# Second attention block: an extra 224-column TensorE product per group, ahead of the wait for the first norm's rows

### What is the reference?

```python
h = _layernorm(x, p['n1g'], p['n1b'])            # first norm
xw = _window_partition(h)                        # windows of 49 tokens
qkv = xw @ p['qkv_w'].T + p['qkv_b']
attn = softmax(q * SCALE @ k^T + bias + mask)
o = (attn @ v) @ p['proj_w'].T + p['proj_b']
x = shortcut + _window_reverse(o)
y = _layernorm(x, p['n2g'], p['n2b'])            # second norm
return x + gelu(y @ p['w1'].T + p['b1']) @ p['w2'].T + p['b2']
```

### What was edited?

For k = 1, `pe_xt` first issues one product of the identity with the first 224 columns of `w_up`, into the unused columns of `ps_o`. Nothing reads the result and no semaphore is set by it. In TensorE's list it stands behind the transposes of `pe_xt2` and ahead of the two waits of `pe_xt`.

```diff
+        def pe_idle(pe):
+
+            nc.tensor.matmul(ps_o[:, PAIRS * NH * HV:], ident[:, :], w_up[:, 0:512 - PAIRS * NH * HV], start=True, stop=True)
+
         def pe_xt(pe, group):
             g = group.g
+            if k:
+                pe_idle(pe)
             pe.wait_ge(norms["ln1"]["chain"].sem, g * LN_N + LN_N)
             after(pe, v_ready, g)
```

### Where does the old version spend its time?

One profiled execution on the slowest core, in us unless ns is written; L12 is line 12 of the kernel. 1 busy time (PEld: TensorE's weight loads), 2 busy tenths in 40 slices (PEclk: granted clock), 3 DMA queues, 4 the chain that ended last, 5 costly groups with the idle time before them and its releaser, 6 DMA issues. The chain is left out here.

```text
span 10963.8 us, 241090 instructions
## 1 busy us (share of the span) xinstructions
PE 8929.7 (81%) x81570; PEld 6020.6 (55%) x81570; DVE 6057.1 (55%) x17569; ACT 3575.2 (33%) x6611; POOL 4409.4 (40%) x7166
## 2 busy tenths in 40 slices
PE   7999999996888888885899799799799588898400
PEld 5666666664555555553566566566566366454200
DVE  7888888875666666664333333333333277455322
ACT  4555555553555555553111111111111022222100
POOL 4655566554555555542100110100110067555655
PEclk9999999997999999997999899999999878678755
DMA  0000000000000000000000000000000011547699
GB/s 7 12 13 13 12 11 12 13 14 12 15 15 15 15 15 15 15 16 14 2 2 2 3 2 2 3 2 2 2 2 2 6 48 45 32 37 38 51 49 59
DMA packets 428784, 176.45 MB, mean 16 GB/s; under 512 B 367831, under 2 KB 407451, under 8 KB 428315
## 3 DMA queue, kind: packets, MB, share of 16 engines
q0 software_dynamic: 28928, 29.68, 9.1%
q1 hardware_dynamic: 398716, 139.05, 5.1%
q10 hardware_dynamic: 672, 0.80, 0.0%
HBM read 100.33 MB, written 94.77 MB: 18 GB/s over the span
## 5 line engine op out<-in xcount | busy, mean ns | idle before, releaser
L644 POOL TENSOR_SCALAR k_rows<-kt,head_mask 64x196 f32<-64x196 f32 x3840 | 1691.5, 457 | 1288.0 <-ACT kt L522 1235.8
L569 DVE TENSOR_REDUCE row_max<-bank 128x8 f32<-128x392 f32 x1024 | 577.0, 563 | 971.7 <-PE bank L448 960.1
L532 ACT COPY probs_t<-bank 128x512 f32<-128x512 f32 x1024 | 599.5, 585 | 1405.4 <-PE bank L459 1381.3
L448 PE MATMUL bank<-k_rows,q_rows 128*64 128x392 f32 x3840 | 1004.9, 548 | 4.8 <-POOL k_rows L644 4.5
L472 PE MATMUL bank<-v_blk,probs_t 128*64 128x18 f32 x16384 | 924.2, 214 | 1.7 <-DVE oa L595 1.7
L472 PEld LDWEIGHTS bank<-v_blk,probs_t 128*64 128x64 f32 x16384 | 821.7, 137 | 168.8 <-issue 160.3
L1518 POOL TENSOR_SCALAR f_d_ends<-f_dps,f_cnow 128x64 f32<-128x64 f32 x56 | 23.9, 442 | 1951.6 <-DVE f_dps L1432 1951.6
L368 POOL TENSOR_TENSOR ln_rstd<-ln_var,neghalf 128x4 f32<-128x4 f32 x512 | 519.3, 1014 | 575.3 <-DVE ln_var L345 575.3
L2069 POOL DMA_INDIRECT e_rows<-sorted_rows,e_index x512 | 542.7, 1060 | 389.8 <-DVE e_index L2061 246.7
L459 PE MATMUL bank<-ident,probs 128*128 128x128 f32 x4096 | 635.7, 278 | 63.2 <-ACT probs L526 62.9
L572 DVE TENSOR_TENSOR probs<-bank,row_max 128x392 f32<-128x392 f32 x1024 | 582.2, 569 | 106.5 <-DVE row_max L569 0.5
(11 more groups left out here) (395 smaller groups left out, 18409.2 us busy)
## 6 DMA issues: line engine op xcount, KB each, us to landing
answers<-e_res SPq DMA_DIRECT2D x128, 128.0 KB, 3.2
first<-xo SPq DMA_DIRECT2D x256, 49.0 KB
xa<-shifted_in SPq DMA_DIRECT2D x256, 49.0 KB
second<-xo SPq DMA_DIRECT2D x256, 49.0 KB
r_xg<-x_tokens SPq DMA_DIRECT2D x49, 256.0 KB, 2.8
sorted_rows<-r_packed SPq DMA_DIRECT2D x49, 256.0 KB, 2.1
c_xg<-x_tokens SPq DMA_DIRECT2D x49, 256.0 KB, 15.3
out<-c_res SPq DMA_DIRECT2D x49, 256.0 KB, 25.0
```

Of the source, the lines that this page charges most:

```text
L448: i = nc.tensor.matmul(ps_s[p % 2][HALF * half:HALF * half + HALF, 0:KEYS], q_rows[:, u, w, :], rows_of(group)[:, u, w, :, :].rearrange("p ...
L532: nc.scalar.copy(probs_t[:, p % 2, :, :].rearrange("p a b -> p (a b)"), ps_pt[p % 2][:, :]).then_inc(pt_ready, 1)
L569: nc.vector.tensor_reduce(row_max[:, p % 2, :], s, AX.X, ALU.max).then_inc(max_ready, 1)
L644: i = nc.gpsimd.tensor_scalar(rows_of(group)[0:C, u, windows, h, :], src_k, head_mask[:, h:h + 1], 1.0, ALU.mult, ALU.mult)
```

### How long did it take before?

| what | value |
|---|---|
| median of 3 runs | 10978.01 us (10937.3 to 10985.17) |
| the profiled execution, its span | 10965.54 us, 10963.8 us |
| TensorE matmul busy | 8929.7 us (81%) |
| VectorE busy | 6057.1 us (55%) |
| GpSimd busy | 4409.4 us (40%) |
| ScalarE busy | 3575.2 us (33%) |
| TensorE, 2700 to 2800 us (second block) | 89.52 of 100 us busy, granted clock 0.93 |

### What was predicted before the run?

It took the second block's group, 20.15 us, as a loop of VectorE work, then TensorE work. 10978 us before, plus 48 us for the product and 20 us for clock falls, gave 11046 us, range 10890 to 11085 us.

### Faster or slower?

The edit cost 0.76% of the run time.

With the change the kernel took 11043.95 us in the median (five runs, 11028.92 to 11080.82), against 10966.41 us for the kernel before: ratio 1.0076, 95% interval 1.0051 to 1.0102. That is 77.5 us slower between the medians.

What follows compares the result with a forecast made beforehand.

Steps and rivals of the forecast that it cites:

- The product does not fill the idle time: TensorE's list, second block: the product stands behind the second norm's transposes, so it misses the 1.88 us idle time and lengthens the loop.
- 0.38 us of own time, 48 us in all: TensorE half of the second block's loop: the 224-column product adds 0.38 us a group, 48 us over 128 groups.
- two passes for a product: TensorE: a product of 512 columns was said to take 1.02 us in two passes with their fill.
- its upper bound: TensorE: 1.02 us for a product of 512 columns bounds the product of 224 columns by 0.45 us.
- A tenth more groups with a fall, 20 us: TensorE's clock, second block: the longer loop makes a tenth more groups meet a half-clock fall, at 1.5 us each, 20 us.
- four groups in five: Second block before the change: mean clock 0.93 means about 2.8 us a group at half clock, so about four in five meet falls.
- The other side: Work right behind TensorE's idle time keeps the clock up: 150 us back against 48, about 10876 us; faster by over 0.5%: 0.25.

### Why the forecast of a slowdown was right, and where its sum was short

The main cause is the place of the product in TensorE's list. It stands behind the second norm's transposes, and so behind the wait in which TensorE idles; every group's loop through TensorE got longer by the product, and with it 21 more groups met a fall of the clock to half, which lasts 3.4 us and costs 1.6 us of a group. In the trace the second block takes 80.8 us more: 127 x 0.37 = 47 us of own time, and 21 x 1.60 = 34 us for 125 instead of 104 groups with a fall.

- **The product does not fill the idle time: right.** The idle time ahead of the second norm's transposes was 1.88 us and is 1.90 us with the change, and the wait that the product was put ahead of had been met long before. With the same product ahead of the second norm's wait (and in another bank), a group took 20.15 us with a fall and 18.57 us without, the 20.14 and 18.54 us of the kernel before, and the kernel was faster than before, at a ratio of 0.9932. The Trainium skill, "TensorE: Matmul & The Clock Gate", section "Step-by-step: what each phase is for", says that matmuls stay in program order and only weight loads are pulled ahead; the trace agrees, the product begins at 3524.46, after the transposes that began at 3523.64, though all it reads had long been there.

- **0.38 us of own time, 48 us in all: right.** Where the clock fell only behind the product, groups of the change took 20.51 us, 0.37 us more than the 20.14 us before; without a fall it was 18.93 us, in the one group that shows it, against 18.54 us. Of four products in a row each further one added 0.38 us to TensorE's busy time. The forecast spoke of two passes for a product, where the trace shows two instructions; its upper bound, 224/512 of the time of a product of 512 columns, does not depend on that. The Trainium skill, "FP8 and Floating Point Precision", section "TensorE Precision Notes", puts true FP32 at four passes through the array; by that 224 columns at 2.4 GHz, counted at one column a cycle, are an estimated 0.37 us, which agrees with the difference measured. At half clock the product takes 0.75 us, but that is not its price: a fall costs about 1.6 us of a group with the product (20.51 - 18.93 us) as without it (20.14 - 18.54 us).

- **A tenth more groups with a fall, 20 us: the term that was mis-sized.** That four groups in five met one before was right (104 of 128). But 21 more did, not 13, at 1.60 instead of 1.5 us: 34 us. The forecast counted only on a somewhat longer loop. What it missed is that two falls in a row stand 20.48 us apart. Before, a group with a fall took 20.14 us, so each fall came 0.34 us later in its group, until one group escaped; with the product a group takes 20.48 to 20.51 us, and the falls keep their place from group to group. With a product of 112 columns in the same place a group took 20.36 us, so each fall came only 0.12 us later in its group than the one before; 118 groups met one, and the kernel was slower by a ratio of 1.0036. That the falls then stay 0.13 us ahead of the end of the idle time for most of the block is seen in the trace; that this place holds itself, because half clock in idle time costs nothing, is an argument that no run tested.

- **The other side, that work right behind the idle time keeps the clock up: did not happen.** The mean clock in the block went from 0.93 to 0.91. What kept it up was work in the idle time: four such products there left 0.18 us of idle time, the clock stayed at 1.00, the block took 165.4 us less, and the ratio was 0.9837.

So the sum of 48 + 20 = 68 us stands against 77.5 us between the medians and 80.8 us in the block; the range and the direction held. That the forecast time, 11046 us, lies only 2 us from the measured 11043.95 us is luck: it started from 10978 us, 11.6 us above the median of the kernel before as measured with the change, and its sum for the change was 9.5 us short.

### What carries over to other kernels?

A product that is meant to fill an engine's idle time has to stand ahead of the wait that ends that idle time. Which wait that is, is read from the releaser and from the order of the list, not from the nearest wait in the code: here the same product lost 0.8% behind the wait and won 0.7% ahead of it. Where the clock falls and rises once a group, look at several groups in a row before pricing a change: an average of 0.93 was a mix of groups of 20.14 and 18.54 us, and here both the group's length and the work in its idle time changed the mix.

### What did the hardware show that was not expected?

Successive falls of the clock stood 20.48 us apart in the kernel before, with 112 columns and with the change, for groups of 20.14, 20.36 and 20.48 us: their spacing did not follow the group. And a longer group did not escape them: with two products in a row (20.93 us a group) 125 groups met a fall, and 21 of these falls lasted 6.8 us instead of 3.4 us, at a group of 22.14 us. About 80 us had been expected there; the ratio was 1.0110, about 127 us. Why these falls lasted longer stays open.

A product of 0.37 us in the idle time shortened it by more than that, from 1.89 to 1.32 us: the trace shows it busy for 0.65 us when it stands alone. With that, 59 instead of 104 groups met a fall, though over a microsecond of idle time was left. They came in runs of three groups, with three groups without a fall between them, at an idle time of 1.31 to 1.33 us in most; so the length of the idle time alone does not say whether a fall follows.
